# Two-stream attention context with its high and low values in one weight tile, and a new order of the work around it

## What was changed

- The tile `vdiag` holds, for each batch entry, the 64 columns of v's high part beside the 64 columns of its low part. `attend` does two matmuls per batch entry (both parts of v by the high probabilities, and both by the low ones) where it did three; rows 0 to 63 of the PSUM bank hold the high v's product and rows 64 to 127 the low v's.
- The two products have to be added. ScalarE copies the low rows into `soft` (`o_copy_lo`), VectorE adds the high rows (`o_total`), ScalarE rounds the sum into `o_h` (`o_split`) and VectorE takes the rest (`o_rest`). There were two steps, ScalarE's copy and VectorE's rest, each in two halves of 64 partitions.
- TensorE's order: `queries(g+1, 0)` stands ahead of `out_proj`, and `queries(g+1, 1)` ahead of `scores(g, 2)`.
- In the orders of ScalarE and VectorE, the conv's input split, the context and the transposition of the features (`xph_rest`, `y_context`, `y_transpose`, `y_rest`) and the expert gates (`coef_exp`, `coef_2`, `coef_3`) stand earlier, and the rests of the last probabilities later.
- At the start, the raw k/v and convolution weights lie in `soft` and not in `tmp`, and ScalarE's first `c1_bias` no longer waits for `kvc_lo`. A memset of `vdiag` is gone.

The DMA, the semaphores' declaration and the changed counts of `zeroed` are left out of the diff.

```diff
--- before.py
+++ after.py
@@ -90,7 +90,7 @@
         o_h = sb("o_h", [P, 2, PH, GT], F32R)
         q_x = sb("q_x", [P, 2, PH * GT], F32R)
         kdiag = sb("kdiag", [P, 2, HC, GT], F32R)
-        vdiag = sb("vdiag", [P, (2 * GB + 1) * 4 * HD], F32R)
+        vdiag = sb("vdiag", [P, GB, 2, 4 * HD], F32R)
@@ -133,9 +133,17 @@

             return q_x[:, s, :].rearrange("p (b c s) -> p b c s", b=GB, c=PH)[:, :, 2 * k:2 * k + 2, :]

-        def av_part(half, q):
-
-            return avbank[q][0:64].rearrange("p a (b h s) -> p h s (a b)", b=2, h=HC)[:, 4 * half:4 * half + 4]
+        def av_part(half, q, s):
+
+            return avbank[q][64 * s:64 * s + 64].rearrange("p a (b h s) -> p h s (a b)", b=2, h=HC)[:, 4 * half:4 * half + 4]
+
+        def o_sum(q):
+
+            return soft[:, q, :].rearrange("p (h n) -> p h n", h=PH)
+
+        def o_all(b, s, q):
+
+            return o_of(b)[:, s, :, q * P:(q + 1) * P]

...
-        def o_part(b, s, half, q):
-
-            return o_of(b)[64 * half:64 * half + 64, s, :, q * P:(q + 1) * P].rearrange("p h (s b) -> p h s b", b=4)
+        def o_sum_part(half, q):
+
+            return o_sum(q)[64 * half:64 * half + 64].rearrange("p h (s b) -> p h s b", b=4)
...
-        kv_in = tmp[:, 0, 0:128].rearrange("p (t n) -> p t n", t=PH)
+        kvc = soft[:, 0, :]
+        kv_in = kvc[:, 0:128].rearrange("p (t n) -> p t n", t=PH)
@@ -518,16 +527,16 @@
                 pe.wait_ge(p_lo01 if q == 0 else p_lo23, 2 * (b + 1))
                 for m in range(4):
                     n = 4 * q + m
-                    vs = [vdiag[:, (s * GB + n) * 4 * HD:(s * GB + n + 2) * 4 * HD] for s in (HI, LO)]
-                    ps = [probsT[:, s, n].rearrange("p a b -> p (a b)") for s in (HI, LO)]
-                    mm = split_mm(avbank[q][:, m // 2, m % 2 * GT:(m % 2 + 1) * GT],
-                                  vs[HI], vs[LO], ps[HI], ps[LO], True, True)
+                    v_both = vdiag[:, n].rearrange("p s n -> p (s n)")
+                    for s in (HI, LO):
+                        mm = pe.matmul(avbank[q][:, m // 2, m % 2 * GT:(m % 2 + 1) * GT], v_both,
+                                       probsT[:, s, n].rearrange("p a b -> p (a b)"), start=s == HI, stop=s == LO)
                 mm.then_inc(av_mm, 1)

             def out_proj(b, q):

-                pe.wait_ge(o_hi, 2 * (NQ * b + q + 1))
-                pe.wait_ge(o_lo, 2 * (NQ * b + q + 1))
+                pe.wait_ge(o_hi, NQ * b + q + 1)
+                pe.wait_ge(o_lo, NQ * b + q + 1)
                 for c in range(PH):
@@ -626,16 +635,21 @@
                     kv(g + 1)
                 else:
                     kv(g + 1)
+                    queries(g + 1, 0)
                     pe.wait_ge(out_add, NQ * (b - 1) + 1)
                     out_proj(b, 0)
                     pe.wait_ge(out_add, NQ * b)
                     out_proj(b, 1)
                 scores(g, 0)
                 scores(g, 1)
-                queries(g + 1, 0)
+                if first:
+                    queries(g + 1, 0)
+                else:
+                    queries(g + 1, 1)
                 scores(g, 2)
                 scores(g, 3)
-                queries(g + 1, 1)
+                if first:
+                    queries(g + 1, 1)
                 if more:
                     mix(g + 2)
                 conv(b, 0)
@@ -770,10 +784,13 @@
                 copy(probsT[:, HI, 2 * p:2 * p + 2].rearrange("p a b c -> p (a b c)"),
                      soft[:, 4 + p % 2, :]).then_inc(p_hi, 1)

+            def o_copy_lo(b, q, half):
+                act.wait_ge(av_mm, NQ * b + q + 1)
+                copy(o_sum_part(half, q), av_part(half, q, LO)).then_inc(o_copy, 1)
+
             def o_split(b, q):
-                act.wait_ge(av_mm, NQ * b + q + 1)
-                for half in range(2):
-                    copy(o_part(b, HI, half, q), av_part(half, q)).then_inc(o_hi, 1)
+                act.wait_ge(o_add, 2 * (NQ * b + q + 1))
+                copy(o_all(b, HI, q), o_sum(q)).then_inc(o_hi, 1)

@@ -806,7 +823,15 @@

             def front_and_back(g, first=False, more=True):
                 b = g - 1
+                o_copy_lo(b, 0, 0)
+                o_copy_lo(b, 0, 1)
+                o_copy_lo(b, 1, 0)
                 o_split(b, 0)
+                o_copy_lo(b, 1, 1)
+                if not first:
+                    act.wait_ge(v_tr, g + 1)
+                    act.wait_ge(k_spread, 16 * HC * (g + 1))
+                    kv_split(g + 1)
                 o_split(b, 1)
                 if first:
@@ -816,26 +841,37 @@
                     c1_split(g + 1, 1)
                     split_weight("wd", 0)
                     split_weight("wd", 1)
-                act.wait_ge(v_tr, g + 1)
-                act.wait_ge(k_spread, 16 * HC * (g + 1))
-                kv_split(g + 1)
-                if first:
+                if first:
+                    act.wait_ge(v_tr, g + 1)
+                    act.wait_ge(k_spread, 16 * HC * (g + 1))
+                    kv_split(g + 1)
                     split_weight("wd", 2)
                     split_weight("wd", 3)
                 elif more:
                     x_split(g + 2)
+                if not first:
+                    xph_split(b, 0)
                 exp(g, 0)
-                xph_split(b, 0)
-                exp(g, 1)
+                if first:
+                    xph_split(b, 0)
+                    exp(g, 1)
+                act.wait_ge(s_mm, PAIRS * (g + 1))
                 q_split(g + 1, 0)
+                if not first:
+                    exp(g, 1)
                 xph_split(b, 1)
                 exp(g, 2)
-                exp(g, 3)
+                if first:
+                    exp(g, 3)
                 y_context(b, 0)
+                if not first:
+                    exp(g, 3)
+                    y_split(b, 0)
                 if more:
                     act.wait_ge(c1_mm, NQ * (g + 3))
                 probs_split(g, 0)
-                y_split(b, 0)
+                if first:
+                    y_split(b, 0)
                 if more:
                     c1_bias(g + 2, 0)
@@ -847,13 +883,13 @@
                 if more:
                     c1_split(g + 2, 0)
                     c1_split(g + 2, 1)
+                coef_exp(b)
                 probs_split(g, 2)
                 probs_split(g, 3)
+                h_split(b, 0)
                 if first:
                     for c in range(PH):
                         split_weight("wu", c)
-                coef_exp(b)
-                h_split(b, 0)
                 h_split(b, 1)

             act.wait_ge(mlp_mm, 1)
@@ -868,11 +904,10 @@
             act.activation(kv_in[:, :, 0:HD], kv_in[:, :, 0:HD], ACT.Copy, scale=HD ** -0.5).then_inc(kv_scaled, 1)
             act.wait_ge(kv_scaled, 1)
             copy(wkv[:, HI], kv_in.unsqueeze(2).to_broadcast((P, PH, 4, 2 * HD)))
-            copy(wconv[:, HI].rearrange("p a b -> p (a b)"), tmp[:, 0, 128:512]).then_inc(kvc_hi, 1)
+            copy(wconv[:, HI].rearrange("p a b -> p (a b)"), kvc[:, 128:512]).then_inc(kvc_hi, 1)
             for c in range(PH):
                 split_weight("wq", c)
             act.wait_ge(agg_done, 1)
-            act.wait_ge(kvc_lo, 1)
             c1_bias(0, 0)
@@ -937,7 +976,11 @@
             probs_split(g, 2)
             probs_split(g, 3)
             coef_exp(b)
+            o_copy_lo(g, 0, 0)
+            o_copy_lo(g, 0, 1)
+            o_copy_lo(g, 1, 0)
             o_split(g, 0)
+            o_copy_lo(g, 1, 1)
             o_split(g, 1)
             h_split(b, 0)
             h_split(b, 1)
...


             pool.memset(kdiag[:].bitcast(F32).rearrange("p a b c -> p (a b c)"), 0.0).then_inc(zeroed, 1)
-            pool.memset(vdiag[:].bitcast(F32), 0.0).then_inc(zeroed, 1)
             pool.memset(xphase[:, :, :, 0:P + 2:P + 1].bitcast(F32), 0.0).then_inc(zeroed, 1)
@@ -992,17 +1034,18 @@
                     ALU.mult).then_inc(mix_ready, 1)

             def v_spread(g):
-                pool.wait_ge(zeroed, 3)
+                pool.wait_ge(zeroed, 2)

                 pool.wait_ge(v_tr, g + 1)
                 if not (isinstance(g, int) and g == 0):
                     pool.wait_ge(av_mm, NQ * g)
-                pool.tensor_tensor(
-                    vdiag[:, 0:2 * GB * 4 * HD].rearrange("p (n c d) -> p n c d", c=4, d=HD),
-                    vnat.rearrange("p (n e) -> p n e", e=2 * HD)[:, :, HD:2 * HD].unsqueeze(2)
-                    .to_broadcast((P, 2 * GB, 4, HD)),
-                    kp("quad").unsqueeze(1).unsqueeze(3).to_broadcast((P, 2 * GB, 4, HD)),
-                    ALU.mult).then_inc(v_ready, 1)
+                for s in (HI, LO):
+                    last = pool.tensor_tensor(
+                        vdiag[:, :, s, :].rearrange("p b (c d) -> p b c d", c=4),
+                        vnat.rearrange("p (s b e) -> p s b e", s=2, b=GB)[:, s, :, HD:2 * HD].unsqueeze(2)
```

(69 more changed lines are left out.)

## What the kernel has to compute

```python
def softmax_attention(h, Wq, Wkv, Wo):          # h (64, 32, 512), 32 heads of 16, one k and one v for all heads
    q = (h @ Wq).reshape(b, s, 32, 16)
    k, v = split(h @ Wkv)                        # each (b, s, 16)
    scores = einsum('bqhd,bkd->bhqk', q, k) * 16 ** -0.5 + alibi, causal
    return einsum('bhqk,bkd->bqhd', softmax(scores), v).reshape(b, s, 512) @ Wo

def block(x, cond_128, ...):
    x = x + softmax_attention(cond(x, cond_128), Wq, Wkv, Wo)   # cond: a 32x32 mix of positions per batch entry
    c2 = conv9_grouped(x) + context(cond_128)                   # convolution over the features
    coeffs = softmax(mean(c2) @ Wq2.T @ keys.T)                 # one weight per expert and batch entry
    return x + c2 @ W_org.T + einsum('be,bser,ero->bso', coeffs, c2 @ lora_down, lora_up)
```

## Baseline

| | |
|---|---|
| time, median of 3 runs (lowest to highest) | 387.85 us (386.95 to 389.18) |
| time of the profiled execution, and its span | 387.27 us, 385.5 us |
| mean granted clock of TensorE | 0.991 |
| PE busy | 356.7 us (93%), 2160 matmuls |
| PEld busy | 313.0 us (81%) |
| DVE busy | 281.3 us (73%), 503 instructions |
| ACT busy | 157.7 us (41%), 309 instructions |
| POOL busy | 160.6 us (42%), 140 instructions |
| HBM traffic | 71 GB/s over the span |

### One profiled run, no edit

One profiled execution on the slowest core, in us unless ns is written; L12 is line 12 of the kernel. 1 busy time (PEld: TensorE's weight loads), 2 busy tenths in 40 slices (PEclk: granted clock), 3 DMA queues, 4 the chain that ended last, 5 costly groups with the idle time before them and its releaser, 6 DMA issues. The chain is left out here.

```text
span 385.5 us, 6136 instructions
## 1 busy us (share of the span) xinstructions
PE 356.7 (93%) x2160; PEld 313.0 (81%) x2160; DVE 281.3 (73%) x503; ACT 157.7 (41%) x309; POOL 160.6 (42%) x140
## 2 busy tenths in 40 slices
PE   3899789798999999999999999999999998999896
PEld 2599668686898988988898988888897986787695
DVE  2959998886669955988578956986578749784453
ACT  4645754463326322552337322662235224431400
POOL 4496655867348205660348106640237025510000
PEclk9999999989999999999999999999999998999999
DMA  8759104010342113310340123110350003203101
GB/s 278 284 121 301 26 27 138 4 24 2 109 113 57 26 51 103 118 27 0 109 159 11 20 62 101 54 28 0 111 163 18 11 27 111 82 2 85 51 29 54
DMA packets 23219, 29.88 MB, mean 78 GB/s; under 512 B 2464, under 2 KB 12832, under 8 KB 23200
## 3 DMA queue, kind: packets, MB, share of 16 engines
q1 hardware_dynamic: 22448, 28.18, 23.9%
q10 hardware_dynamic: 752, 1.45, 1.1%
HBM read 19.13 MB, written 8.39 MB: 71 GB/s over the span
## 5 line engine op out<-in xcount | busy, mean ns | idle before, releaser
L1013 POOL TENSOR_TENSOR soft<-soft,smx 128x512 f32<-128x512 f32 x32 | 33.7, 1052 | 48.2 <-DVE smx L1238 48.0
L1000 POOL TENSOR_TENSOR vdiag<-tmp,keep 128x1024 fp32r<-128x1024 f32 x8 | 15.8, 1972 | 90.9 <-PE aux L410 90.8
L766 ACT ACTIVATE soft<-soft 128x512 f32<-128x512 f32 x32 | 20.2, 631 | 65.1 <-POOL soft L1013 65.0
L1024 POOL TENSOR_TENSOR soft<-soft,srec 128x512 f32<-128x512 f32 x32 | 36.6, 1145 | 12.0 <-DVE srec L1245 11.5
L408 PE MATMUL feat<-y,wd 128*128 128x256 f32 x128 | 36.7, 287 | 0.0
L409 PE MATMUL feat<-y,wd 128*128 128x256 f32 x128 | 36.2, 283 | 0.0
L410 PE MATMUL feat<-c,wq 128*128 128x256 f32 x128 | 36.2, 282 | 0.0
L409 PE MATMUL feat<-c,wq 128*128 128x256 f32 x128 | 36.2, 282 | 0.0
L410 PE MATMUL feat<-y,wd 128*128 128x256 f32 x128 | 36.1, 282 | 0.0
L408 PE MATMUL feat<-c,wq 128*128 128x256 f32 x128 | 36.1, 282 | 0.0
L720 ACT ACTIVATE probsT<-soft 128x512 fp32r<-128x512 f32 x32 | 20.2, 638 | 28.6 <-DVE soft L1256 28.5
(11 more groups left out here) (235 smaller groups left out, 1121.3 us busy)
## 6 DMA issues: line engine op xcount, KB each, us to landing
xin<-swap SPq DMA_DIRECT2D x16, 256.0 KB, 2.6
x<-in_x SPq DMA_DIRECT2D x14, 256.0 KB, 2.7
swap<-x SPq DMA_DIRECT2D x14, 256.0 KB, 2.4
out<-x SPq DMA_DIRECT2D x14, 256.0 KB, 2.0
staging<-in_x SPq DMA_DIRECT2D x6, 512.0 KB, 4.6
kdiag<-kv_hl SPq DMA_DIRECT2D x60, 32.0 KB, 2.0
wq_raw<-in_wq SPq DMA_DIRECT2D x2, 512.0 KB, 8.6
wo_raw<-in_wo SPq DMA_DIRECT2D x2, 512.0 KB, 11.0
```

The costliest lines, as they stand in the source:

```text
L766: act.activation(soft[:, p, :], soft[:, p, :], ACT.Exp).then_inc(s_exp, 1)
L1000: pool.tensor_tensor(vdiag[:, 0:2 * GB * 4 * HD].rearrange("p (n c d) -> p n c d", c=4, d=HD), vnat.rearrange("p (n e) -> p n e", e=2 * HD ...
L1013: pool.tensor_tensor(s, s, smx[:, p, :].unsqueeze(2).to_broadcast((P, 2 * HC, SEQ)), ALU.subtract).then_inc(s_sub, 1)
L1024: pool.tensor_tensor(s, s, srec[:, p, :].unsqueeze(2).to_broadcast((P, 2 * HC, SEQ)), ALU.mult).then_inc(s_norm, 1)
```

## A guess before measuring

TensorE was taken to set the time in the steady groups. Six groups at 0.9 us plus 0.4 at the start, less a few tenths in new waits, gave about 5.5 us: 387.85 to 382.4 us, range 379.3 to 387.0.

## Measured

Run time went up by 0.95%.

The changed kernel is slower: 391.68 us (391.41 to 395.27, 4 runs) against 388.51 us (386.95 to 389.33, 4 runs), a ratio of 1.0095 with a 95% interval of 1.0062 to 1.0127.

What follows compares the result with a forecast made beforehand.

Steps and rivals of the forecast that it cites:

- Gates early shortens the h chain: Loop groups, h chain: one rest fills VectorE's 0.70 us wait, another leaves; part of 0.57 us idle may return.
- The steady groups should hide: Steady groups, attend to out_proj: first half's sum ready about 4.3 us after attend starts, covered by 4.8 us of TensorE work.
- Eight attend matmuls fewer are 0.96 us per group: Attend: 8 of 24 matmuls go, 0.12 us each; 0.96 us of TensorE work per group, 7.7 us over 8 groups.
- Six groups at 0.9 us: Six groups between first and last: each gets 0.9 us shorter, the main term of the forecast's sum.
- just meets: Queries moved: way from out_proj to conv shortens by 1.44 us, yet xphase's low part, ready at 200.86, is just in time.
- I give back most of the 0.96 us: First and last group: less work covers the longer way to out_proj, so most of each group's 0.96 us is lost.
- The start gives 0.4 us at most: Start: the bias's wait for wconv's rest (to 15.43 us) goes, but it waits for agg_bias; 0.4 us at most.
- strongest way to the other side: VectorE, nearly packed between scores and h, late with xphase, y or coefficients: six groups wait 1.5 us and more, about 391 us.

## Looking back

### Why the prediction was wrong

**Forecast: 382.4 us, faster. Measured: 391.68 us for 388.51, slower by 0.95%.** The main cause is one step that the change moves only in the first group: ScalarE's split of the weight `wu` now stands behind the gates' exponential, the last two probability splits and the first split of h. GpSimd's rests of `wu` then end at 95.36 us, TensorE idles 5.06 us ahead of the first `lora_up`, and from the first of the 24 matmuls behind the idle time to the next attend it is 8.15 us, at a granted clock of 0.66, instead of 5.93. From the end of `lora_down` to the next attend it is 13.2 us where it was 7.7; the rest of the first group got 0.8 us shorter. With `wu` moved ahead of the gates' exponential, and nothing else, the changed kernel took 386.21 us, 0.6% faster than before; with `wu` put behind the gates' exponential and the first split of h in the kernel before, that took 392.40 us, for 387.71. These two runs settle it, from both sides. A second loss, 2.6 us in the last stretch, is told below.

**"Gates early shortens the h chain": right in the loop, wrong where it counted.** The argument followed the h chain (hidden values, split, rest, `lora_up`) in a steady group, and there it came out as said: the idle 0.33 to 0.57 us ahead of `lora_up` is gone from all loop groups. The step that failed is that the first group was judged by the steady one plus a small loss for `out_proj`. The diff shows the weight split standing between the moved steps, but the sum has no term for it. In the first group `lora_up` has a second input, and its chain (ScalarE, then 5.8 us of GpSimd) was the later one as soon as it moved by 2.8 us: in the kernel before, GpSimd ended at 91.78 us and TensorE started at 93.16, 1.4 us of slack. With `wu` moved ahead of the h split alone, and so still behind the gates' exponential and the probability splits, the changed kernel took 391.87 us: these wait for VectorE and held it too.

**"The steady groups should hide" the longer way to `out_proj`: right, and barely.** The first half was to be ready 4.3 us after attend's start, with 4.8 us of work to cover it. It was ready after 4.8, and `out_proj` started 0.1 us later.

**"Eight attend matmuls fewer are 0.96 us per group": right for each loop group, not for the ends.** With a third matmul, whose product is written over, put back on top of the early `wu`, the loop's groups got 0.9 to 1.0 us longer. Over the whole kernel it cost 2.5 us (388.74 for 386.21; about 3.4 by the ratios to the kernel before) and not 7.7. The first group got 1.1 us shorter with it, because the clock stayed up and the first half of `out_proj` took 2.98 us instead of 4.11. The last stretch got 1.0 us shorter: the extra matmuls filled part of a wait (0.99 us for 1.51), and the write to DRAM with the issue of its read took 2.30 us for 3.04, for a reason that no run shows.

**"Six groups at 0.9 us": 2.8 us came, of 5.4.** The six stretches between the second attend and the last changed by -0.25, -1.32, -0.27, -1.07, -0.04 and +0.13 us. In the two poor ones of the loop (-0.25 and -0.27), VectorE's rest of the second half of `xphase` now stands where GpSimd subtracts the maxima. Where the rest came behind the start of GpSimd's subtraction it ended 0.55 us after that had ended, and VectorE's next steps came about 1 us later than in the good groups, up to a 0.60 us wait of TensorE for the bias. In the first of them the rest came late because the second half of the swap reached ScalarE 0.8 to 1.15 us later than in the good ones; in the second it missed by 0.03 us, with the transfer as in the good ones. With that rest put back behind the first sum of exponentials all four groups took 41.7 to 41.9 us, though the median time (386.05 us) did not tell it. In the sixth group (-0.04) there is no mix of a later group between scores and conv. The forecast that `xphase`'s low part "just meets" conv holds with a mix in between; without it TensorE waited 1.48 us there, where it had waited 0.2. In the seventh (+0.13) it waited 0.52 us inside attend for a rest of probabilities and 0.39 us ahead of `out_proj`, two waits that the kernel before did not have there.

**"I give back most of the 0.96 us" in the last group: it gave back 3.6.** The last stretch, from the last attend to the end, grew by 2.6 us although it has eight matmuls fewer. Timeline of DVE and PE of the changed kernel there:

```profile
345.07 1.40 DVE L1309 TENSOR_TENSOR soft<-score,soft 64x512 f32<-64x512 f32 x2
...
347.16 0.69 DVE L1314 TENSOR_TENSOR q_x<-soft,q_x 128x512 fp32r<-128x512 f32 x1
348.00 0.47 PE L417 MATMUL score<-wo,q_x 128*128 128x512 f32 x1 [1.52 <-DVE q_x L1314]
...
351.87 0.68 DVE L1319 TENSOR_TENSOR x<-score,x 128x512 f32<-128x512 f32 x1
...
359.98 0.48 PE L417 MATMUL aux<-xphase,wconv 128*128 128x512 f32 x1 [2.11 <-DVE xphase L1261]
```

From the gates to `out_proj` there are now an addition, a rounding and a rest in a row where two steps did, and TensorE waits 1.52 us. The residual behind `out_proj` starts 3.87 us after `out_proj` instead of 3.33, behind h work of VectorE that came later too. The swap through DRAM follows it: its write and the issue of its read took 3.03 us for 2.30, and conv starts 11.98 us after `out_proj` for 10.65. That is 1.0 us up to `out_proj` and 1.3 us from there to conv, of the 2.6. I had counted the longer way as hidden except for about the saving. The changed kernel and three variants of it, all with two attend matmuls, have this stretch at 47.1 to 47.4 us, with 3.03 to 3.11 us for the write and the issue of its read; the kernel before and its variant with the late `wu` have 44.7 and 45.0, and the new way with a third matmul 46.4, all three with 2.30 or 2.31 us. So the slower transfer is no chance of one run, but what slows it stays open.

**"The start gives 0.4 us at most": 0.18 us.** The bias does start right behind `agg_bias`, but the first attend is held by the probabilities as before.

The forecast's strongest way to the other side, VectorE late in every group, ended at 391 us, close to the measured time, but that is chance: the loop groups were faster, and the loss sits in one place of the first group and in the last stretch.

### What to carry to other kernels

When steps are reordered in a routine that has a special first pass, list what stands between the moved steps in that pass, and follow every input of the instruction behind them, not only the chain that the steady pass waits for: here a weight's preparation had 1.4 us of slack, and it was moved by 2.8 us. Work that waits for nothing, such as the splitting of a loaded weight, goes ahead of steps that wait for another engine. And price an idle time of TensorE with what follows it: 5.06 us of waiting cost 2.2 us more in slow matmuls. Where a step of VectorE moves, look too at what GpSimd does at its new place: a start 0.12 us later against GpSimd's made one pass 0.9 us longer.

### What the hardware showed

The clock answered to how many matmuls `attend` holds. In the stretch from 43 to 60 us, where TensorE works in short pieces between waits of 0.7 to 2.2 us, the changed kernel and its three variants with two matmuls per batch entry had a granted clock of 0.80 and a half-speed mix (6 matmuls in 2.9 us). The kernel before, its variant with the late `wu`, and the changed kernel with a third matmul had 1.00 and 1.63 us. A third matmul that computes nothing new therefore made the first group 1.1 us shorter than the same kernel's without it. The Trainium skill, "TensorE: Matmul & The Clock Gate", section "What's actually happening", says that the throttled clock is the default and that activity releases it. By that rule taking work away from a thinly filled stretch can slow what stays, and the traces agree.

VectorE's passes that read two SBUF operands got longer while GpSimd was at work on `wu`: 1.53 and 1.75 us between 91 and 94.2 us, for 0.69 elsewhere. A pass that reads PSUM and a small SBUF operand (`tmp<-feat,coef`, 90.44 us) kept its 0.69. The Trainium skill, "GPSIMD Engine Reference", in its table of specifications, says that GpSimd shares its SBUF interface with VectorE and contends with instructions of two SBUF inputs. These rows agree. It worked the other way too: the same four rests of GpSimd took 5.03 us before, 5.06 with `wu` ahead of the gates, and 5.84 to 5.88 in the three kernels where they fell among VectorE's rests. In the loop the pass that started first kept its time: a rest of VectorE that began 0.09 us ahead of a subtraction of GpSimd took 0.69 us and made that 1.51 us long for 1.05, and one that began 0.03 us behind it took 1.57 us and left it at 1.05.
